# Layer 3's attention divided by keys, weight columns on VectorE, a new order of the work, no dummy matmuls among the steps

**Profiler page.** How to read it: one execution, slowest core, us unless ns; L and a number is a source line. 1 busy time by engine, 2 the same in 40 slices (tenths; PEclk the granted TensorE clock), 3 DMA queues, 4 the chain that set the end, 5 groups by cost and what they waited for, 6 DMA issues and landing times.

```text
span 262.6 us, 6853 instructions; the slowest of 8 cores (256.0 to 263.3 us)
## 1 busy us (share of the span) xinstructions
PE 231.2 (88%) x2825; PEld 160.7 (61%) x2825; DVE 142.6 (54%) x360; ACT 132.1 (50%) x199; POOL 75.0 (29%) x180
## 2 busy tenths in 40 slices
PE   7597799999998999999999799988986687989786
PEld 6337444555664578578788597766675233466665
DVE  4565999976572161531724644725554996044240
ACT  2245235576377634375488646373551058913541
POOL 7139422224221020130205707222164222011020
PEclk9999999999799995999999989999999869999999
DMA  5566605213010130240000000000034000000000
GB/s 108 159 173 184 166 3 141 53 56 86 15 49 3 49 92 22 58 116 0 2 0 0 4 0 0 2 2 0 4 94 120 0 4 1 3 0 2 2 0 20
DMA packets 10547, 11.79 MB, mean 45 GB/s; under 512 B 2196, under 2 KB 7557, under 8 KB 10518
## 3 DMA queue, kind: packets, MB, share of 16 engines
q10 hardware_dynamic: 3024, 5.93, 8.4%
q1 hardware_dynamic: 6310, 3.76, 5.7%
q0 software_dynamic: 1184, 1.68, 2.3%
HBM read 6.90 MB, written 0.13 MB: 27 GB/s over the span
## 4 chain that ended last, share of the span: by engine, by line
PE 58%; DVE 19%; ACT 8%; issue 7%; POOL 4%; DMA 4%; POOLq 0%; ACTq 0%; DVEq 0%
PE bank L1336 8%; DVE mx L995 7%; PE bank L1399 4%; PE bank L1376 4%; PE bank L1309 3%; PE bank L1349 3%; PE bank L1314 3%; PE bank L1276 2%; PE bank L1493 2%; ACT pr L748 2%; ACT pr L759 2%; PE bank L1522 2%; PE bank L1429 2%; PE bank L1279 2%; DVE xf L1008 2%
## 5 line engine op out<-in xcount | busy, mean ns | idle before, releaser
L748 ACT ACTIVATE pr<-bank 128x1024 f32<-128x1024 f32 x48 | 47.0, 1025 | 32.4 <-PE bank L1314 21.3
L995 DVE TENSOR_REDUCE mx<-bank 128x2 f32<-128x1024 f32 x48 | 56.0, 1218 | 12.0 <-PE bank L1279 7.9
L593 POOL TENSOR_TENSOR rstd<-var,eps_pow 128x2 f32<-128x2 f32 (+1 forms) x17 | 11.1, 654 | 77.5 <-DVE var L955 77.5
L1531 PE MATMUL bank<-ones 128*128 128x128 f32 x182 | 27.3, 287 | 0.9 <-DVE mx L995 0.9
L1531 PEld LDWEIGHTS bank<-ones 128*128 128x128 f32 x182 | 24.1, 199 | 4.2 <-DVE mx L995 2.5
L1336 PE MATMUL bank<-pr,va 128*32 128x256 f32 x384 | 25.7, 394 | 0.2 <-ACT pr L748 0.2
L1008 DVE TENSOR_REDUCE xf<-bank 128x8 f32<-128x616 f32 x16 | 12.0, 793 | 25.1 <-PE bank L1354 19.3
L1032 DVE TENSOR_TENSOR x<-x,bank 128x128 f32<-128x128 f32 (+1 forms) x15 | 5.2, 349 | 26.1 <-PE bank L1522 13.6
L1336 PEld LDWEIGHTS bank<-pr,va 128*32 128x32 f32 x384 | 10.6, 111 | 9.7 <-issue 3.4
L722 ACT ACTIVATE xt<-bank,affine 128x256 f32<-128x256 f32 (+1 forms) x17 | 8.7, 524 | 12.2 <-DVE affine L869 7.4
L1376 PE MATMUL bank<-qx,kblk 32*77 32x128 f32 x320 | 12.3, 289 | 2.8 <-DVE xmtb L1015 1.3
(11 more groups left out here) (263 smaller groups left out, 485.4 us busy)
## 6 DMA issues: line engine op xcount, KB each, us to landing
held_last_w<-last_w ACTq DMA_DIRECT2D x4, 358.0 KB, 3.1
ks<-qp POOLq DMA_DIRECT2D x16, 64.0 KB, 2.3
ks<-qp SPq DMA_DIRECT2D x12, 64.0 KB, 2.6
qs<-qp SPq DMA_DIRECT2D x12, 64.0 KB, 2.5
held_late_w<-late_w ACTq DMA_DIRECT2D x2, 320.0 KB, 3.1
va<-setup_m ACTq DMA_DIRECT2D x2, 320.0 KB, 3.0
ks<-setup_o ACTq DMA_DIRECT2D x2, 298.5 KB, 3.2
qs<-qp POOLq DMA_DIRECT2D x9, 64.0 KB, 2.4
```

The lines of the kernel that those rows point to most:

```text
L748: act.activation(pr[:, at:at + 2, :], wide(k), ACT.Exp, scale=SCALE).then_inc(act_done, 1)
L995: dve.tensor_reduce(dst[:, :, g, qb], b[:, :, :], AX.X, ALU.max).then_inc(dve_done, 1)
L1531: pe.matmul(dummy[:, 0:P], ones[:, :], ones[:, :], start=True, stop=True)
```

**Old kernel.**

- time, median of 3 runs: 264.54 us
- profiled execution: its time / the span of the core shown (core 2): 265.68 / 262.6 us
- spans of the 8 cores: 256.0 to 263.3 us
- busy: TensorE / its weight loads: 231.2 us (88%) / 160.7 us (61%)
- busy: VectorE / ScalarE / GpSimd: 142.6 / 132.1 / 75.0 us
- largest groups: `max` on VectorE 56.0 us x48; `exp` 47.0 us x48; dummy matmuls of FILL_OF 27.3 us x182
- mean granted TensorE clock of the cores: 0.941 to 0.980 of full speed

**Computes.**

```python
# layer 0: adaLN modulation, masked self attention with rope, cross attention, MLP, each behind a gate
mod = cond_global @ adaLN_W + adaLN_b            # 9 vectors of 128: shift, scale, gate x 3
x = x + g_msa * self_out; x = x + g_x * cross; x = x + g_mlp * mlp_out
...
# layer 1: a router over 3 experts whose input holds the condition ("anchor")
combined = concatenate([nx, evidence, anchor]); h = silu(combined @ e_w1 + e_b1)
routed = sum(softmax(router_logits) * (h @ e_w2 + e_b2)); x = x + g * (routed @ out_w + out_b)
...
# layer 2: cross attention, ss = silu(c) @ W_ss + b_ss for queries and for keys
# layer 3:
c_proj = silu(c) @ W_mod + b_mod                 # shift, scale, gate x 2
attn_w = softmax(einsum('bhqd,bhkd->bhqk', q, k) * scale)     # 512 x 512, no mask
attn_out = einsum('bhqk,bhkd->bqhd', attn_w, v) @ W_proj + b_proj
x = x + gate_a * attn_out; x = x + cross attention; x = x + gate_m * mlp
```

**Modification.** Layer 3's self attention is divided by keys. Each lane's 256 keys get a maximum and exponentials of their own (8 steps of `max` and 8 of `exp` for each half, each `max` a 128x1024 read as before, now of two blocks of queries by 256 keys), and both halves multiply lane 0's queries. The half of lane 1 writes its maximum into other rows of the same `qs`, each half of `ks` has the minus ones in its own rows. At the end each half's sums and values are scaled by the exponential of its maximum less that of both and added (`mix_max`, `mix_exp`, `mix_t`, and in `heads_t` for each tile). The columns of 12 modulation vectors and of 7 anchors are computed on VectorE, from weights that the host has transposed, against a condition broadcast over the partitions; gates and biases come as rows, the value biases are added on ScalarE (`attn_t`), and transposes of the second expert weights are gone, as the host does them. MERGE and the banks are new. FILL_OF holds only zeros; the 20 warm-up matmul records ahead of the first step stay.

```diff
 UNIT = 2 * 2 * LB
+MAXES = {0: 2 * LB, 3: 2}
...
+SUMS = ((3, 4, 6, 7), (9, 10, 11, 12), (13, 14, 16, 17))
+GATES = ((2, 5, 8), (15, 18))
...
              + cross(s, 1, 1) + mlp(s, 0, 2) + layer1(s) + cross(s, 2, 4) + (norm(s, 5) if s else [("tiles", tile_middle)]) + split(s, 3, 1))
     if s:
-        return steps + of(s, ("v", 3))
-    return (steps + split(s, 3, 0) + of(s, ("bias", 3)) + of(s, ("v", 3)) + core(s, 3) + [("tiles", tile_end)])
+        return steps + of(s, ("v", 3)) + core(s, 3)
+    return (steps + split(s, 3, 0) + of(s, ("bias", 3)) + of(s, ("v", 3)) + core(s, 3) + of(s, ("mix_max",), ("mix_exp",), ("mix_t",)) + [("tiles", tile_end)])
...
 def tables():
 
-    return of(0, ("mods", 0), ("ident_bf",), ("prep",), ("mods", 1), ("gates", 0), ("mlp_gates", 0), ("mods", 2),
-              ("anchors",), ("e2_t", 0), ("e2_t", 1), ("e2_out", 0), ("e2_out", 1), ("bias_rows",), ("e2_bias",), ("values_clear",), ("gates", 1), ("mlp_gates", 1))
+    return of(0, ("mods",), ("cond_b",), ("ident_bf",), ("prep",), ("sums", 0), ("gates", 0), ("mlp_gates", 0), ("sums", 1), ("sums", 2), ("gates", 1),
+              ("anchors",), ("e2_out", 0), ("e2_out", 1), ("e2_prod",), ("values_clear",), ("e2_bias",), ("mlp_gates", 1))
 
 
...
 MERGE = (
-    "abdaabfbccabcfeaaeaabaabaabbbabbaabaaadbeaaebacbbbbdbbhhhhhbghgghfhghgihggihiflhgiflilifljhghgkgijhhijgfllijjkgcgiggilif"
-    "cjlkkiijdikldfijlmkjmjllckfmlkkmakdnllmanfkmlmkamakammddakknkdammnmammnfmnhnnnhgnbhhfgbgiibgbcibfibjbcbjllfkjacllafkmkma"
-    "kaamfmanacaaacnaaanbacbababbaabacababbababbaabaaabbabbbabababababdcbabdabcbbaababahhghbhbggbbigbibbiijbbbjllljklokmkomkm"
-    "mopnpnoponppbpobopbbbaaaabaaaabaaabbabacbbabbaahbhhhghhgghhghhgigigghihihhigghggiihgijiijgiigjjjgiiijjijjjrqrqrrqrqqrqrr"
-    "qrrrrqqrqrqqqrrqrrqqrrrqrqrqrqqqrqqrqrqq")
+    "aaadcffabcceeababaaaaaaabaaaabbbaabbbebbabbfbcbadbbcdbhhhehhhgbghbgghfghfihiggglihhiiglhilgjlfifjhikhjggkfhglijflkjigkci"
+    "llgicgjilkijfkdilijkmmljjlmamllckfdmmnkakcmdakklmananlmmkanfnmmakddkkamdmhhghmmnnfnfnnfhbgibgigbbbiibjbcjdjbalfllaklakmm"
+    "akkmafamanncnbabafbabbcbabbbbaacccaabbabaabababacaabdaababaabaababbbaaaaabbabbbababahhhghbbgbgiigbiibbjbjjbobpllopkoolmk"
+    "pomoplpoppkakamaaaaamnananaaaaaabbbbahhbbhgbghbggbbbhigbbghbhbiggghglglijgiglgilikkgglkjklikklkljkimmkkkkajcmmjkkakkmmnn"
+    "jmmnannnrqrrqrqrrrrqrqqqrrrqrqqrqqqrrqrrqrrqrqrqrqqrqqrqqrrqqq")
 
...
 FILL_OF = (
-    "000000000d00000040005000000000000000000000000000000000000000000000000000000000000000000000000000000000000000000000000000"
-    "00000030000000000000000001000000000020001000000000120000000000000000000000000000003000000300000000000013000005200d000000"
-    "300001100000000100000000000000000000002021005201000000000000310130000200")
+    "000000000000000000000000000000000000000000000000000000000000000000000000000000000000000000000000000000000000000000000000"
+    "000000000000000000000000000000000000000000000000000000000000000000000000000000000000000000000000000000000000000000000000"
+    "0000000000000000000000000000000000000000000000000000000000000000000000")
 
...
         def rows_of_max(engine, s, a, u_, e):
 
-            side, top = 3 * UNIT // 2, HALF * e + TOP
-            engine.dma_start(qs[a][s][top:top + 2 * PLANES + 1:PLANES, 2 * u_:2 * u_ + 2, :].rearrange("r g (t n) -> r (g t) n", t=LB),
+            side, top = 3 * UNIT // 2, HALF * e + TOP + (3 * PLANES * s if a == 3 else 0)
+            if a == 3 and s:
+                engine.wait_ge(pe_done, count("pe", (0, "exp", a, u_, 1)))
+            engine.dma_start(qs[a][0 if a == 3 else s][top:top + 2 * PLANES + 1:PLANES, 2 * u_:2 * u_ + 2, :].rearrange("r g (t n) -> r (g t) n", t=LB),
                              mrow[s][side * e:side * (e + 1), u_, :]).then_inc(mrows[s][u_][e], 16)
 
...
+                def affine_of(n_, sh, sc):
+
+                    if n_ < 3:
+                        dve.tensor_scalar(affine[:, n_, 0:1], mod[:, sc:sc + 1], 1.0, cols[:, C_NW + n_:C_NW + n_ + 1], ALU.add, ALU.mult)
+                    else:
+                        dve.tensor_scalar(affine[:, n_, 0:1], mod[:, sc:sc + 1], 1.0, None, ALU.add)
+                    return dve.tensor_copy(affine[:, n_, 1:2], mod[:, sh:sh + 1])
...
+                def column(o, w_row, c, start):
+
+                    return dve.tensor_tensor_reduce(w_row, w_row, cond_b[:, c, :], 1.0, start, ALU.mult, ALU.add, o)
+
+                def sums(k, s, part):
+
+                    name = ("mods_b", "setup_m", "setup_m")[part]
+                    dve.wait_ge(loaded_mods, 16)
+                    dve.wait_ge(loaded_later[name], 16 * LOADS[name])
+                    dve.wait_ge(dve_done, count("dve", (0, "cond_b")))
+                    for i, m in enumerate(SUMS[part]):
+                        ins = column(mod[:, m:m + 1], w_sums[part][:, i, :], 0 if part == 0 else 1, mod_b[:, m:m + 1])
                     do(ins)
-                    if part < 2:
...
                         for c in range(2):
                             dve.tensor_copy(affine[:, 3, c:c + 1], cols[:, C_GB + c:C_GB + c + 1])
                             dve.memset(affine[:, 6, c:c + 1], 1.0 - c)
...
+                def gates(k, s, l):
+
+                    dve.wait_ge(loaded_later["rest_w"], 16 * LOADS["rest_w"])
+                    dve.wait_ge(loaded_later["rows"], 16)
+                    dve.wait_ge(pe_done, count("pe", k))
+                    n_ = len(GATES[l])
+                    do(dve.tensor_tensor(gate_row[l][:, :, :], blocks(bank(k)[:, 0:n_ * D], n_), row_of[:, R_GATE[l]:R_GATE[l] + n_, :], ALU.add))
+                    if l == 0:
+                        dve.tensor_tensor(g_o0[:, :], w_o0[:, :], gate_row[0][:, 0, :], ALU.mult)
+                        dve.tensor_tensor(g_co[:, :], w_co[:, :], gate_row[0][:, 1, :], ALU.mult).then_inc(dve_done, 1)
                     else:
...
-                            dve.tensor_scalar(affine[:, n_, 0:1], mod[:, sc:sc + 1], 1.0, None, ALU.add)
-                            dve.tensor_copy(affine[:, n_, 1:2], mod[:, sh:sh + 1])
-                    g, m = G_MLP[part - 1], part - 1
...
+                def anchors(k, s):
+
+                    dve.wait_ge(loaded_later["setup_o"], 16 * LOADS["setup_o"])
+                    dve.wait_ge(loaded_mods, 16)
+                    dve.wait_ge(dve_done, count("dve", (0, "cond_b")))
+                    for i in range(7):
+                        ins = column(anchor[:, i:i + 1], w_anchor[:, i, :], 0, cols[:, C_E1 + i:C_E1 + i + 1])
+                    ins.then_inc(dve_done, 1)
...
-                def anchors(k, s):
-
-                    dve.wait_ge(pe_done, count("pe", k))
-                    dve.tensor_tensor(anchor[:, :], bank(k)[:, 0:7], cols[:, C_E1:C_E1 + 7], ALU.add)
-                    dve.tensor_copy(rt_all[:, :], bank(k)[:, 7:7 + E]).then_inc(dve_done, 1)
-
...
                 def max(k, s, a, hg, p):
                     dve.wait_ge(pe_done, count("pe", k))
                     dst, b = mx[s][:, hg, :].rearrange("p (e g t) -> p e g t", e=2, g=2), wide(k)
+                    if a == 3:
+                        dve.tensor_reduce(dst[:, :, p, :], b[:, :, :].rearrange("p e (t n) -> p e t n", t=LB), AX.X, ALU.max).then_inc(dve_done, 1)
+                        return
                     g, qb = p // LB, p % LB
                     dve.tensor_reduce(dst[:, :, g, qb], b[:, :, :], AX.X, ALU.max).then_inc(dve_done, 1)
...
+                def mix_max(k, s):
+
+                    for h in range(2):
+                        dve.wait_ge(dve_done, count("dve", (h, "max", 3, HG - 1, 1)))
+                    do(dve.tensor_tensor(top[:, :, :], mx[0][:, :, :], mx[1][:, :, :], ALU.max))
+                    for h in range(2):
+                        for t in range(LB):
+                            one, both = (o.rearrange("p u (e g t) -> p u e g t", e=2, g=2)[:, :, :, :, t] for o in (mx[h][:, :, :], top[:, :, :]))
+                            ins = dve.tensor_tensor(apart[:, h, t, :].rearrange("p (u g e) -> p u e g", u=HG, g=2), one, both, ALU.subtract)
+                    ins.then_inc(dve_done, 1)
+
+                def scaled(o, k, h, t, at):
+
+                    for ab in range(2):
+                        f = share[:, h, t, 8 * ab:8 * ab + 8].rearrange("p (q j o) -> p j q o", q=2, o=1).to_broadcast([P, 4, 2, 16])
+                        ins = dve.tensor_tensor(o[:, 2 * t + ab, :].rearrange("p (j q w) -> p j q w", j=4, q=2),
+                                                bank(k)[:, (at + ab) * P:(at + ab + 1) * P].rearrange("p (j q w) -> p j q w", j=4, q=2), f, ALU.mult)
+                    return ins
+
+                def mix_t(k, s):
+                    dve.wait_ge(pe_done, count("pe", k))
+                    dve.wait_ge(act_done, count("act", (s, "mix_exp")))
+                    for t in range(LB):
+                        ins = scaled(acc, k, 0, t, 2 * t)
+                    ins.then_inc(dve_done, 1)
+
```

(115 more changed lines are left out.)

224 lines of the change are left out of this document (96 added, 128 removed).

**Outcome.** The edit cost 1.6% of the run time.

The changed kernel took 267.39 us (median of 15 runs, 265.66 to 268.88), the kernel before 263.55 us on the same chips (median of 15, 261.51 to 267.10). The ratio is 1.0161, with a 95% interval of 1.0122 to 1.0200: slower by 1.6%, where 258.5 us and a range of 250 to 265.5 were forecast. The profiled execution took 266.81 us, its slowest core (5) spans 264.8.

A forecast was written before the change was run, and what follows sets the result against it. The prediction took the start of layer 3's attention as bound by a latency, then VectorE. It summed 264.5 - 6 - 1.5 - 2 + 4.5 = 259.5, said 258.5 us for gaps closed elsewhere, with 8 chances in 10 between 250 and 265.5.

The forecast's parts named there:

- A clock that falls more often without dummies: TensorE's clock, with the dummy matmuls gone: falls more often, costing 1.5 us.
- Dummies on the chain: Dummy matmuls are 27.3 us of TensorE's busy time, mostly in idle time; removing those on the chain saves 1.5 us.
- The strongest way to the other side: Latency-bound stretches without dummies: clock of 0.76 spreads to some 40 us, costing 10 us: 270 us; slower by over 2%: 0.11.
- Dividing the attention: Layer 3's attention: about 20 us behind lane 1's landing instead of 29, 9 us off; net -6 after the later landing.
- later landing: Layer 3's attention: the lane that comes last lands some 3 us later, sharing the engines with the maxima.
- Work off TensorE where it is full: Taking one-column matmuls, transposes and bias rows from TensorE gives some -2 us where it is full.
- columns on VectorE: Nineteen columns on a VectorE that maxima fill early on cost 1.5 us.
- Mixing the halves: Three VectorE operations more in a tile's chain, costing 1.5 us.

**Why the prediction was wrong.**

The main cause of the measured slowdown is that the 91 dummy matmuls are gone. Taking them out of the kernel before, and nothing else, cost 16.1 us (279.6 us against 263.5). Putting 23 of them back into the changed kernel, behind layer 3's self attention alone, brought it from 1.6% slower to 1.2% faster than before (260.2 us against 263.4). The dummies had kept TensorE's granted clock at 1.00, the level of 2.4 GHz, through a tail in which it waits for VectorE and ScalarE again and again; without them it lies at 0.50, 1.2 GHz, for at least 18 of the 38.7 us that the tail (from layer 3's last product with the values to the last MLP product) takes on core 0, and the same score matmul takes 775 ns instead of 457.

The Trainium skill describes this for waits on DMA on its page "TensorE: Matmul & The Clock Gate", section "HAM oscillation — how this bites in real kernels": the wait between two bursts of matmuls throttles TensorE, and the next burst starts at the lower clock. The traces here agree for waits on VectorE and ScalarE, with 0.50 behind a stretch in which TensorE was busy for 2.93 of 6 us.

Point by point:

- **"A clock that falls more often without dummies, +1.5 us."** This is the step that failed, in its size. The tail alone lost 7.8 us by it (38.7 us without dummies, 30.9 with 23 of them), and the kernel before lost 16.1 us when all its dummies were taken out. The prediction had read 0.76 between 210 and 220 us as what the clock did with dummies, and took them for a small help. What should have warned is the stretch from 190 to 200 us of the kernel before (core 2): the clock at 1.00 with 8.63 of 10 us busy, of which 4.95 are dummies by their own records.
- **Dummies on the chain, -1.5 us.** Some do stand on the chain: on core 2 of the kernel before, 3.0 us of the chain that ended last are theirs. But this gain and the clock's 1.5 us were set to cancel, and the measured sum of the two is a loss, 16.1 us in the kernel before.
- **The strongest way to the other side** (no dummies to keep the clock up, so that the 0.76 of one stretch spreads to some 40 us in which matmuls are on the chain, 270 us) named the mechanism that came, and 270 was nearer to the measured 267.4 than 258.5. Slower by over 2% had been given a chance of 0.11.
- **Dividing the attention, 9 us off less 3 us of later landing.** The first figure held: from lane 1's first scores to the end of the last product with the values it is 20.0 to 20.9 us, forecast 20, before 28.6 to 29.8. The second was too small: counted from the end of layer 1, those scores come 5 us later on three cores and 9 us later on the other five, whose clock fell to half some 8 us earlier (0.50 to 0.54 from 176 to 184 us, against 0.94 to 1.00). The net between the end of layer 1 and the last product with the values was 3.5 us on the three (61.8 to 58.3), 0.2 on the five, and not 6. What makes up the first 5 us was not separated; in them GpSimd cuts lane 0's maxima and issues planes one after the other, and the clock is at 0.50 to 0.65 (180 to 200 us, core 0).
- **Work off TensorE where it is full, -2 us, against columns on VectorE, +1.5.** Together better than forecast: layer 1 ends 3.3 us earlier (160.4 us against 163.7), though the dummies are gone there too, and though VectorE is busy for 11 us more over the whole kernel, 7.4 of them for the nineteen columns (339 to 414 ns each and 77 to 79 ns to read the sum). How much of it is the new order and how much the columns was not separated.
- **Mixing the halves, +1.5 us.** About right at full clock: 30.9 us of tail with 23 dummies against 29.5 before the change. Without dummies it costs 6.2 us (38.7 against 32.5 with the mixing left out), and the half clock lasts longer with it (18 us on end against some 7).

Added up with measured sizes, against the medians of the kernel before: on cores 0, 1 and 3 of the changed kernel -3.7 ahead of layer 2, -3.5 around the divided attention, +1.4 for the mixing and +7.8 for the tail's clock are +2.0 us; on the other five -3.1, -0.2 and +9.3 are +6.0. The 3.8 us measured over 15 runs on the slowest core lie between. One reason is in the profiled executions: in the kernel before, two cores reach the end of layer 1 late (169.0 and 170.1 us, median 163.7), and in the changed kernel none does (158.7 to 161.7).

**What to carry to other kernels.**

A dummy matmul is priced by what the clock would be without it, not by its busy time; before taking dummies out, look for stretches that they fill (here 4.95 of 8.63 us busy, between 190 and 200 us), and count the matmuls on the chain behind them at half clock. A restructuring that shortens one stage and adds a pause to TensorE elsewhere should be timed with dummies placed for its own order: of the old counts, the 23 of the tail gained 7.8 us there, and the 22 of the opening put beside them made the kernel 2 us slower. A new pause ahead of a long run of dependent matmuls can cost several times its own length: mixing the halves cost 1.4 us of tail at full clock, and 6.2 us without dummies.

**What the runs showed of the hardware that was not expected.**

- TensorE was at half clock for 18 us while it was busy for 4.6 to 5.5 of every 6 us (222 to 240 us, core 0 of the changed kernel), its matmuls being 1.55 to 1.70 times as long as at full clock.
- In the tail a float32 matmul over 32 partitions with 308 columns took 775 ns at half clock and 457 at full, one with 128 columns 419 and 271: ratios of 1.70 and 1.55, and not 2.
- 22 dummies more in the opening, at 19 to 36 us on core 7, made the kernel 2 us slower (262.2 us against 260.2): in layer 3, at 214 to 221 us, the clock then fell to 0.56 on that core, where it stood at 1.00 without them.
- The same program has its clock fall at different moments on cores that have done the same: in the changed kernel, with TensorE busy for 6.19 and 6.22 of the 8 us before, it stood at 1.00 on core 1 and at 0.50 on core 2 from 176 to 184 us, and lane 1's scores came 4 us later on core 2.
